# Which engine makes the last sums of which block of tokens, at the end of a two-layer gated cross-attention network with a mixture of experts

## What was changed

GpSimd makes the sums of block 1 in place of block 3; VectorE those of blocks 0, 2 and 3 in this order; SyncE stores the blocks in the order 0, 2, 1, 3. Nothing else differs: the same instructions, of the same shapes and in the same number, on the same engines. Each wait for a block's landing or for its sums goes with the block. Below line 466 the line numbers are three higher in the changed kernel.

```
             def store(k):
 ...
-            for k in range(NBLK - 1):
-                sp.wait_ge(sem("x_final"), 2 * k + 2)
-                store(k)
+            sp.wait_ge(sem("x_final"), 2)
+            store(0)
+            sp.wait_ge(sem("x_final"), 4)
+            store(2)
             sp.wait_ge(sem("x_last"), 3)
-            store(NBLK - 1)
+            store(1)
+            sp.wait_ge(sem("x_final"), 6)
+            store(3)
             sp.wait_ge(sem("stored"), 16 * NBLK)
...
             def add_last():
-                k = NBLK - 1
+                k = 1
                 pool.wait_ge(sem("v_step"), 49)
                 pool.wait_ge(sem(f"y_landed{k}"), 16)
...
-            def add_sums(k):
+            def add_sums(n, k):
...
-                        dve.wait_ge(sem("x_final"), 2 * k + 1)
+                        dve.wait_ge(sem("x_final"), 2 * n + 1)
...
-            for k in range(NBLK - 1):
-                add_sums(k)
+            for n, k in enumerate((0, 2, 3)):
+                add_sums(n, k)
```

## The computation

```
def _L1_ffn_ref(x, gate_w, gate_b, w1, b1, w2, b2):
    xf = x.reshape(-1, d)
    gates = xf @ gate_w + gate_b
    scores, idx = jax.lax.top_k(gates, K)
    g = jax.nn.softmax(scores, axis=-1)
    ...
        h = jax.nn.gelu(xf @ w1e + b1e, approximate=False)
        y = h @ w2e + b2e
        return (acc + we[:, None] * y, None)
...
x = x + jnp.tanh(g_ffn[1]) * _L1_ffn_ref(_layernorm(x, axis=-1), ...)
return x
```

## The kernel as it stood

| what | us |
|---|---|
| median of 3 runs | 412.39 (411.47 to 415.35) |
| the profiled execution | 412.65 |
| its span, first to last instruction | 410.9 |
| TensorE busy | 307.9 (75%) |
| VectorE busy | 265.3 (65%) |
| GpSimd busy | 162.6 (40%) |

### Profiler output for the unedited kernel

How to read it: one execution, slowest core, us unless ns; L and a number is a source line. 1 busy time by engine, 2 the same in 40 slices (tenths; PEclk the granted TensorE clock), 3 DMA queues, 4 the chain that set the end, 5 groups by cost and what they waited for, 6 DMA issues and landing times.

```text
span 410.9 us, 7400 instructions
## 1 busy us (share of the span) xinstructions
PE 307.9 (75%) x2316; PEld 250.3 (61%) x2317; DVE 265.3 (65%) x878; ACT 198.1 (48%) x395; POOL 162.6 (40%) x289
## 2 busy tenths in 40 slices
PE   1568785271476999999999999995498999999300
PEld 0457774210333787877877787664398999999300
DVE  4647887498983978978979797855274323232162
ACT  1136664454923667666566666563153544454100
POOL 4350111450552401215272644633627644554432
PEclk9959999575557799999999999998699999999855
DMA  7434672554010111101110111005536878874171
GB/s 196 150 128 180 241 274 46 69 86 109 1 38 2 24 32 24 25 22 46 37 46 21 49 27 40 21 8 172 178 101 203 259 227 246 233 219 137 47 247 51
DMA packets 30618, 43.76 MB, mean 106 GB/s; under 512 B 5075, under 2 KB 24086, under 8 KB 30198
## 3 DMA queue, kind: packets, MB, share of 16 engines
q1 hardware_dynamic: 25798, 35.71, 30.1%
q0 software_dynamic: 3008, 6.23, 4.8%
q10 hardware_dynamic: 1776, 1.38, 1.1%
HBM read 21.99 MB, written 15.01 MB: 90 GB/s over the span
## 4 chain that ended last, share of the span: by engine, by line
PE 63%; DVE 11%; DMA 8%; issue 7%; POOL 6%; ACT 2%; DVEq 0%; SPq 0%; POOLq 0%
PE bank L1419 57%; DMA k_all<-k_hi 3%; DVE x L1390 2%; POOL k_all L315 2%; DVE nmax L1172 1%; PE bank L1734 1%; DMA xg<-sorted_rows 1%; DMA y_in<-y_rows 1%; DVE xn L919 1%; DMA sorted_rows<-token_row,place 1%; PE bank L1667 1%; POOL x L547 1%; PE bank L1445 1%; DMA x<-in_x 1%; PE bank L1679 1%
## 5 line engine op out<-in xcount | busy, mean ns | idle before, releaser
L837 ACT ACTIVATE probs<-bank 128x512 f32<-128x512 f32 x128 | 71.0, 597 | 43.9 <-PE bank L1419 43.7
L1172 DVE TENSOR_REDUCE nmax<-bank 128x2 f32<-128x512 f32 x128 | 81.7, 678 | 4.4 <-PE bank L1419 3.7
L848 ACT ACTIVATE hid<-bank,wbuf 128x256 f32<-128x256 f32 x92 | 39.6, 475 | 52.7 <-PE bank L1419 52.7
L657 POOL DMA_INDIRECT y_rows<-yout,to_row x46 | 44.0, 957 | 39.3 <-DVE yout L1379 31.4
L1419 PE MATMUL bank<-q_st,k_quad 128*128 128x256 f32 x256 | 56.0, 308 | 0.8 <-ACT probs L837 0.7
L1419 PE MATMUL bank<-k_quad,q_st 128*128 128x256 f32 x256 | 53.7, 296 | 1.6 <-ACT q_st L800 0.7
L1419 PE MATMUL bank<-xg_t,wbuf 128*128 128x256 f32 x184 | 45.3, 390 | 2.4 <-issue 1.8
L1419 PEld LDWEIGHTS bank<-q_st,k_quad 128*128 128x128 f32 x256 | 38.7, 193 | 11.9 <-ACT probs L837 11.2
L1419 PE MATMUL bank<-wbuf,hid 128*128 128x128 f32 x368 | 45.0, 275 | 0.5 <-DVE yout L1379 0.5
L1419 PEld LDWEIGHTS bank<-wbuf,hid 128*128 128x128 f32 x368 | 43.0, 192 | 0.8 <-DVE yout L1379 0.7
L1419 PEld LDWEIGHTS bank<-k_quad,q_st 128*128 128x128 f32 x256 | 40.5, 196 | 3.9 <-DVE nmax L1172 2.2
(11 more groups left out here) (237 smaller groups left out, 589.4 us busy)
## 6 DMA issues: line engine op xcount, KB each, us to landing
wbuf<-in_moe_pack SPq DMA_DIRECT2D x23, 578.0 KB, 4.1
sorted_rows<-zeros SPq DMA_DIRECT2D x15, 572.0 KB, 4.1
k_quad<-k_all SPq DMA_DIRECT2D x64, 48.0 KB
xg<-sorted_rows SPq DMA_DIRECT2D x23, 132.0 KB, 3.5
ctx_in<-in_ctx SPq DMA_DIRECT2D x8, 128.0 KB, 2.8
x<-in_x SPq DMA_DIRECT2D x4, 256.0 KB, 5.1
k_all<-k_hi SPq DMA_DIRECT2D x16, 64.0 KB
k_all<-k_lo SPq DMA_DIRECT2D x16, 64.0 KB
```

What stands on the lines that cost most here:

```text
L657: pool.indirect_dma_start(out=y_rows[:, :], out_offset=bass.IndirectOffsetOnAxis(ap=to_row[n % 4][:, i:i + 1], axis=0), in_=yout[n % 3][:, ...
L837: act.activation(probs[quad % 2][:, j, :, :], bank[2 + j % 2][:, :] .rearrange("p (r s) -> p r s", r=2), ACT.Exp, scale=SC1)\
L848: act.activation(hid[n % 2][:, ch, :], bank[ch][:, 0:SLOT], ACT.Gelu, bias=wbuf[n % WB][:, B1P + ch:B1P + ch + 1]).then_inc(sem("gelued"), 1)
L1172: dve.tensor_reduce(nmax[m.par][:, gp, qt, :, j], bank[QUERY_BANKS[u % 3]][:, :].rearrange("p (r s) -> p r s", r=2), AX.X, ALU.max, negate ...
```

## Timing with the edit

The kernel now needs 0.66% less time.

| | kernel before | changed kernel |
|---|---|---|
| median of 20 runs, us | 413.27 (410.51 to 416.43) | 410.07 (407.94 to 413.84) |
| the profiled execution's span, us | 410.9 | 407.2 |
| from the last scatter's issue to the end of the span, us | 24.78 | 22.01 |

The ratio of the times is 0.9934, with a 95% interval from 0.9907 to 0.9962: 0.7% faster, as forecast (409.42 / 412.39 = 0.9928). The profiled span is 3.7 us shorter, more than the change gives: the last scatter was issued at 385.20 us in place of 386.13, and nothing ahead of that was changed. From there to the end the two executions differ by 2.77 us, 0.7% of 413. The medians of 20 differ by 3.20 us, and their interval allows 1.6 to 3.8.

The account below looks back on a forecast made before the run. GpSimd's final DRAIN was taken to bound the kernel. Ending at 407.71 us plus 0.23 gave a 407.94 us span, 2.97 less than 410.91; 412.39 - 2.97 = 409.42, forecast 409.4 us, whole range 408.0 to 412.6.

Parts of the forecast that it names:

- The view that decided: Of five profile views, the end-of-program instructions: GpSimd's DRAIN ends last, at 410.7 us; the stores have 4.2 us to spare.
- The DRAIN's length: End of program: GpSimd's DRAIN again ends 7.77 us after its last addition, at 407.71 us; this mechanism had 74%.
- the bounds: DRAIN after GpSimd's last addition: about 0 or 7.77 us if tied to GpSimd's end, 10.74 if ending at a fixed time.
- The rivals that tied it to the last landing or to VectorE: GpSimd's DRAIN follows the last store's landing (first rival, 411.85 us, 14%), or VectorE's end (412.75 us, 5%).
- The rival of a short DRAIN: GpSimd's final DRAIN becomes short and the stores end the program: 407.7 us, chance 5%.
- The gain of 2.97 us: Last sums: block 1 lands 2.97 us before block 3, so GpSimd and the span end that much earlier.
- VectorE's part: VectorE's same 24 last sums, two held by GpSimd's additions mid-block 2, end near 403.4 us, some 0.35 us later.
- The rule of exclusion: GpSimd's multiplications and VectorE's sums exclude each other: multiplications 5.0 us instead of 3.16, gain 1.1 us, time 411.3; chance 2%.
- The reading from the row: Last sums: beside GpSimd's multiplications, VectorE's sums start one every 0.375 us, without exclusion.
- the prediction's 0.62: Last sums under exclusion: one VectorE sum plus one GpSimd multiplication, 0.275 + 0.35 = 0.62 us for each pair.
- rows 10: Profile rows of GpSimd's same multiplications earlier in the program, without such VectorE sums beside them: median 372 ns.
- The stores' order: End stores: store 1, ready since 399.94 us, loses 1.3 us behind store 2, which nobody waits for.

## Looking back

### Why the prediction was right

All times here are counted from the last scatter's issue (386.13 before, 385.20 after).

| step | forecast | measured |
|---|---|---|
| GpSimd's sums start | 7.97 | 8.10 |
| its eight multiplications take | 3.16 | 3.23 |
| its two additions take | 2.60 | 2.60 |
| its last addition ends | 13.81 | 14.01 |
| the DRAIN ends behind that by | 7.77 | 7.77 |
| VectorE ends | 17.27 | 17.56 |
| the last landing | 19.62 | 19.87 |
| end of the span | 21.81 | 22.01 |

- **The view that decided.** The chain and SyncE's waits name VectorE, the stores and PEq; the DRAINs of line 132 name GpSimd. The last is right, and the runs with a longer GpSimd, with an idle one and without the DRAIN show it.
- **The DRAIN's length.** I took the only length seen and could not say what it was made of; the bounds ran from 0 to 10.74 us. It stayed because GpSimd's DMAs were the same 94, which only the later runs show; the prediction had no such reason for its choice, and in so far it was luck. The rivals that tied it to the last landing or to VectorE fell in two runs. The first one's argument, that a DRAIN of 7.8 us behind a finished engine must wait for something, was right in part: its length goes by the DMAs that GpSimd had issued, not by the stores. The rival of a short DRAIN did not come about here, though a DRAIN can be short: with nothing issued since the last one.
- **The gain of 2.97 us came out as 2.77.** Block 1 took 5.6 us to land and not 5.5 (GpSimd's sums start 0.13 us later from the scatter on), and the multiplications 0.07 us longer. The forecast time, 409.4, came out as 410.07; the kernel before was itself 0.88 us above its first three runs.
- **VectorE's part.** It ended later, as forecast, but by 0.63 us (17.56 behind 16.93) and not 0.35: GpSimd's additions, which hold it, ended 0.20 us later than forecast. Block 2 began 10.61 us behind the scatter, 10.57 forecast, and the stores kept 1.7 us of room, 1.75 forecast. The two sums held beside the additions moved into the middle of block 2, whose eight sums now wait for its landing. In the chain of the changed kernel the four sums that hold these two take 3.56 us, and the eight after them 2.20:

```profile
395.81 3.56 DVE x L1393 x4
...
399.40 2.20 DVE x L1393 x8
```

- **The rule of exclusion.** GpSimd's eight multiplications took 3.23 us; the first five started beside VectorE's block 0, and the third to the sixth 0.38 us apart. The reading from the row so held, here as before. By the rule of the Trainium skill (page "SBUF — State Buffer", section "Who interferes with whom") the prediction had estimated 5.0 us. The trace doesn't agree with that rule here either. The 0.35 us that the prediction's 0.62 puts for one multiplication alone stands in none of its rows; rows 10 have 0.37, which would make it 5.2.
- **The stores' order** was worth nothing that shows (0.13 us, within what repeated runs differ by), for the reason given: nobody waits for them.

### What to carry to other kernels

Look at the DRAINs at the end of the program before believing a chain that ends in the stores: an engine that has finished its work can still be the last. GpSimd's DRAIN cost 0.083 us here for each DMA of some 64 KB that it had issued since its last DRAIN, so its DMAs leave a tail that starts at its last instruction; let its last work end early, give that work to another engine, or place a DRAIN where GpSimd waits anyhow. And count what help costs: GpSimd took eight of 32 sums off VectorE, 2.2 us at 0.275 each, and held it for longer than these take.

### What the runs showed of the hardware that I had not expected

- **The DRAIN's price for each DMA** (or for its 64 KB): 3.67 us for 44, 4.15 for 50, 7.77 for 94, 0.09 for none. The copies at line 315, which are no indirect DMAs, count too: without them the price would be 0.13 us for 28, 0.083 for 50 and 0.10 for 78.
- **The time up to the last scatter varies more than the change is worth.** In eleven profiled executions its issue lay between 383.5 and 390.3 us, though all edits but one lie behind it (the run with the DRAIN split, at 383.5). TensorE's granted clock, as the mean of the execution, went with it: 0.889 at 383.5, 0.892 at 384.7, 0.870 at 388.9, 0.853 at 390.3. Why it differs was not tried. Measured from a common event the end agrees to 0.2 us: 22.01, 22.14 and 22.18 us in the changed kernel, with its old stores, and once more.
